# Where thirteen rounds of expert products turn their gated values on TensorE, in a one-layer token tower, with small reorderings ahead of the rounds

### Which function is being tuned?

```python
h = tok(x)                                          # 8 x 256 tokens, width 192
h = h + attn(layernorm(h))                          # 4 heads of 64
x = layernorm(h)
probs = softmax(x @ router_w)
gates, idx = top_k(probs, 2); gates /= sum(gates)
g = silu(einsum('bsd,edh->bseh', x, w_gate))        # 8 experts, hidden width 192
u = einsum('bsd,edh->bseh', x, w_up)
routed = einsum('bse,bsed->bsd', dense_g, einsum('bseh,ehd->bsed', g * u, w_down))
shared = silu(x @ ws_gate) * (x @ ws_up) @ ws_down  # hidden width 768
alpha = sigmoid(x @ sg_w + sg_b)
out = h + alpha * shared + (1 - alpha) * routed
```

### Which lines change?

TensorE's turns of the gated values of round i - 1 go from the end of round i - 1 to behind the first up product of round i, directly ahead of the turns of the sorted rows of round i + 1. ScalarE's copies of them and VectorE's low parts move with them in those engines' orders. Other edits lie ahead of the rounds: the order of ScalarE's and VectorE's work on the first two groups, fewer filling matmuls on TensorE, GpSimd's memsets and masks, tanh in place of exp for the two gates, and the order of the counting, of the slots and of the shared expert's hidden values. The core of the diff:

```diff
 ROUNDS = SLOTS // LANES
 SHARED = 768
...
-            def embed(g):
+            def embed(g, tiles=range(GT)):
                 if g:
 
-                    act.wait_ge(s_h0, GT * g)
-                for t in range(GT):
+                    act.wait_ge(s_h0, GT * (g - 1) + tiles[-1] + 1)
+                for t in tiles:
                     if t % 2 == 0:
                         act.wait_ge(s_conv, 2 * g + t // 2 + 1)
...
 
             act.wait_ge(s_msk, 16)
             embed(0)
-            embed(1)
 
             act.wait_ge(s_aw[0], 16)
             act.activation(wqk[:, 0::2, :], raw_qk[:, :, :], ACT.Copy).then_inc(s_whi, 1)
-            high_first(0)
+            embed(1, (0, 1))
             act.wait_ge(s_aw[1], 16)
             act.activation(wvg[:, 0::2, :], raw_vg[:, :, :], ACT.Copy).then_inc(s_whi, 1)
+            high_first(0)
+            embed(1, (2, 3))
             high_first(1)
             act.wait_ge(s_const, 3)
             attention(0)
...
-            shared(0, 0, 3)
-            act.wait_ge(s_diff, 1)
-            act.activation(ratio[:, :], diff[:, :], ACT.Exp).then_inc(s_exp, 1)
+            shared(0, 0, 1)
+            act.wait_ge(s_lgv, GROUPS)
             act.activation(one[:, :, 0], lg[:, :, EXPERTS], ACT.Tanh, bias=half_gb[:, 0:1],
                            scale=0.5).then_inc(s_exp, 1)
-            act.wait_ge(s_exp, 2)
-            act.activation(tmp2[:, :, 1], ratio[:, :], ACT.Copy, bias=1.0).then_inc(s_exp, 1)
+            act.wait_ge(s_exp, 1)
             act.activation(alpha[:, 1, :], one[:, :, 0], ACT.Copy, scale=-0.5, bias=0.5).then_inc(s_exp, 1)
             act.activation(alpha[:, 0, :], one[:, :, 0], ACT.Copy, scale=0.5, bias=0.5).then_inc(s_exp, 1)
-            shared(0, 3, HTILES)
+            shared(0, 1, 2)
+
+
+            act.wait_ge(s_diff, 1)
+            act.activation(lean[:, :], diff[:, :], ACT.Tanh, scale=0.5).then_inc(s_exp, 1)
+            act.wait_ge(s_exp, 4)
+            act.activation(gates[:, 0, :], lean[:, :], ACT.Copy, scale=-0.5, bias=0.5).then_inc(s_exp, 1)
+            act.activation(gates[:, 1, :], lean[:, :], ACT.Copy, scale=0.5, bias=0.5).then_inc(s_exp, 1)
+            shared(0, 2, HTILES)
...
             def gate(i, j):
+                if j == 0:
+
+                    wait(act, s_hs, (LANES + 1) * (i - 1) + 1)
                 act.wait_ge(s_gu, LANES * i + j + 1)
...
+            def high_turned(i):
+                act.wait_ge(s_hT, i + 1)
+                act.activation(hsT[:, 0, :], bank[5][:, 0:LANES * P], ACT.Copy).then_inc(s_hTc, 1)
+                for j in range(2):
+                    act.activation(tail_of(hsT[:, 2, :], j), tails_in(bank[6], j, LANES),
+                                   ACT.Copy).then_inc(s_hTc, 1)
+
             def round_(i, odd, before, more, stored=None):
                 gate(i, 0)
+                if before:
+                    high_turned(i - 1)
                 if more:
                     high_rows(i + 1, 1 - odd)
...
                 if before:
                     second_part(i - 1, 1 - odd)
-                act.wait_ge(s_hT, i + 1)
-                act.activation(hsT[:, 0, :], bank[5][:, 0:LANES * P], ACT.Copy).then_inc(s_hTc, 1)
-                for j in range(2):
-                    act.activation(tail_of(hsT[:, 2, :], j), tails_in(bank[6], j, LANES),
-                                   ACT.Copy).then_inc(s_hTc, 1)
 
...
                 round_(2 * n + 2, 0, True, True, n)
             round_(ROUNDS - 2, 1, True, True, (ROUNDS - 3) // 2)
             round_(ROUNDS - 1, 0, True, False, (ROUNDS - 3) // 2)
+            high_turned(ROUNDS - 1)
             shared(3, 0, 1)
             places(ROUNDS - 1, 0, (ROUNDS - 1) // 2)
             second_part(ROUNDS - 1, 0)
...
-                if g + 2 < GROUPS:
+                if 0 < g < GROUPS - 2:
                     next_onehot(g + 2)
                 if g == GROUPS - 1:
                     constants()
                 for m in range(4):
                     feature(g, m)
-                    if g == 0:
-
-                        if m == 0:
-                            scaled_by_gamma(1)
-                        elif m == 1:
-                            embedding_norm(1)
-                        else:
-                            gathered(1, 1, h_of(1), s_h0, (2 * m - 4, 2 * m - 3))
+                    if g == 0 and m == 0:
+                        next_onehot(2)
+                    if g == 0 and m in (1, 2):
+
+                        scaled_by_gamma(1, (2 * m - 2, 2 * m - 1))
                 if g == 0:
-                    variance(1, 1, 1e-5)
+                    embedding_norm(1)
+                    statistics(1, 1, h_of(1), 1e-5, s_h0)
                 if g >= 2:
                     statistics3(g - 2)
...
@@ -1071,14 +1079,14 @@
             gathered(1, 0, h_of(0), s_h0, first)
             variance_first(1, 0, 1e-5)
             scaled_by_gamma(0, second)
+            normed(0, first)
             embedding_norm(0, second)
-            normed(0, first)
             gathered(1, 0, h_of(0), s_h0, second)
             variance_first(1, 1, 1e-5)
+            low_first(0)
+            normed(0, second)
             dve.wait_ge(s_whi, 1)
             weights_low(0)
-            low_first(0)
-            normed(0, second)
             weights_low(1)
             low_first(1)
             gathered(0, 1, lambda t: emb[:, t, :], s_emb)
...
             normed3_last(0)
+            low3(2)
             normed3_last(1)
             logits(0)
-            low3(2)
...
-            shared_hidden(0, 3)
-
-
-            dve.wait_ge(s_exp, 4)
-            step(dve.reciprocal(tmp2[:, :, 2], tmp2[:, :, 1]))
-            dve.tensor_tensor(x3[:, :, 1], tmp2[:, :, 2], alpha[:, 1, :], ALU.mult).then_inc(s_gate, 1)
-            dve.wait_ge(s_gate, 1)
-            aside(dve.tensor_tensor(gates[:, 1, :], ratio[:, :], x3[:, :, 1], ALU.mult))
-            for k in range(2):
+            dve.wait_ge(s_exp, 5)
+            dve.tensor_tensor(x3[:, :, 1], gates[:, 0, :], alpha[:, 1, :], ALU.mult).then_inc(s_gate, 1)
+
+            def places(k):
                 step(dve.tensor_tensor(tmp2[:, :, :], tmp[:, :, :], pick[:, k, :, :].bitcast(F32), ALU.mult))
                 step(dve.tensor_reduce(pos_f[:, k, :], tmp2[:, :, :], AX.X, ALU.add))
                 dve.tensor_copy(pos[:, k, :], pos_f[:, k, :]).then_inc(s_pos, 1)
 
+            places(0)
+            shared_hidden(0, 2)
+            shared_hidden(0, 3)
+            places(1)
+            dve.wait_ge(s_exp, 6)
+            step(dve.tensor_tensor(gates[:, 1, :], gates[:, 1, :], alpha[:, 1, :], ALU.mult))
             shared_hidden(0, 4)
             shared_hidden(0, HTILES - 1)
...
+            def low_turned(i):
+                dve.wait_ge(s_hTc, 3 * i + 1)
+                dve.tensor_tensor(hsT[:, 1, :], bank[5][:, 0:LANES * P], hsT[:, 0, :].bitcast(F32),
+                                  ALU.subtract).then_inc(s_hTl, 1)
+                for j in range(2):
+                    dve.wait_ge(s_hTc, 3 * i + 2 + j)
+                    dve.tensor_tensor(tail_of(hsT[:, 2, :], j, False), tails_in(bank[6], j, LANES),
+                                      tail_of(hsT[:, 2, :], j).bitcast(F32), ALU.subtract).then_inc(s_hTl, 1)
+
             def round_(i, more, odd):
 
+                if i:
+                    low_turned(i - 1)
                 dve.wait_ge(s_kept, i + 1)
                 weighed_hidden(i, odd, 0)
...
-                dve.wait_ge(s_hTc, 3 * i + 1)
-                dve.tensor_tensor(hsT[:, 1, :], bank[5][:, 0:LANES * P], hsT[:, 0, :].bitcast(F32),
-                                  ALU.subtract).then_inc(s_hTl, 1)
...
             low_rows(0, 0)
             add_shared(2, (0, 1, 2), 6)
             for i in range(ROUNDS):
                 round_(i, i < ROUNDS - 1, i % 2)
+            low_turned(ROUNDS - 1)
...
@@ -1408,7 +1420,10 @@
                     for m in range(4):
                         pe.matmul(product_bank(m)[:, cols], wqk[:, w, m * P:(m + 1) * P], xt[:, a, cols],
                                   start=k == 0, stop=k == 4)
-                    if k == 3:
+                    if k == 0:
+                        for _ in range(FILL[2]):
+                            pe.matmul(bank[5][:, 0:D], zero[:, 0:P], zero[:, 0:D], start=True, stop=True)
+                    if k == 2:
                         transposes_first(1)
...
-            shared_up(0, 2)
-            counts(1)
+            shared_up(0, 2, between=lambda: counts(1))
             shared_up(0, 3)
             shared_up(0, 4)
             shared_up(0, 5)
...
             def up(i, j, e, odd):
                 if j == 0:
                     pe.wait_ge(s_xlo, 3 * i + 3)
+
+                    wait(pe, s_hs, (LANES + 1) * (i - 1) + 1)
                 for n, (x, w) in enumerate(pieces(xst[odd], wgu, bass.ds(e * CHUNK, CHUNK), slice(j * P, (j + 1) * P))):
```

(20 more changed lines are left out.)

### What did one profiled run look like?

The page is one execution under the profiler, slowest core; times in us unless marked ns, Lnnn a source line. Parts: engine busy times, 40 slices in busy tenths (PEclk is TensorE's granted clock), DMA queues, the critical chain, the costliest instruction groups (busy, mean ns, idle before and its releaser), DMA issues.

```text
span 278.5 us, 5252 instructions
## 1 busy us (share of the span) xinstructions
PE 260.9 (94%) x1601; PEld 235.9 (85%) x1601; DVE 191.5 (69%) x561; ACT 149.4 (54%) x386; POOL 125.5 (45%) x142
## 2 busy tenths in 40 slices
PE   1797999999999999898999999989999999999994
PEld 1785888898898889576898998989999999998893
DVE  2979998587448699776327523257899899885295
ACT  4157959829738745427403102145887888874210
POOL 0641675346336581100577777300465555566200
PEclk9999999999999999999999999999999999999999
DMA  4508996006005006100124122241343443311496
GB/s 118 209 0 259 269 231 173 0 4 171 0 2 161 8 4 215 40 2 0 43 86 130 57 74 86 74 98 45 105 125 104 120 124 112 89 68 63 136 336 248
DMA packets 22876, 29.15 MB, mean 105 GB/s; under 512 B 5010, under 2 KB 17579, under 8 KB 22852
## 3 DMA queue, kind: packets, MB, share of 16 engines
q1 hardware_dynamic: 19190, 21.76, 28.1%
q0 software_dynamic: 3408, 7.02, 7.3%
q10 hardware_dynamic: 254, 0.08, 0.1%
HBM read 16.38 MB, written 12.46 MB: 104 GB/s over the span
## 4 chain that ended last, share of the span: by engine, by line
PE 62%; DVE 13%; DMA 6%; issue 6%; POOL 5%; ACT 4%; SPq 1%; POOLq 1%; ACTq 0%; DVEq 0%
PE bank L1668 12%; PE bank L1518 7%; PE bank L1441 5%; PE bank L1434 5%; PE bank L1367 4%; PE bank L1535 4%; POOL sorted_x L548 4%; PE bank L1351 4%; PE bank L1451 3%; DMA wgu<-routed 3%; PE bank L1690 3%; PE bank L1688 2%; PE bank L1365 2%; PE bank L1660 2%; PE bank L1675 2%
## 5 line engine op out<-in xcount | busy, mean ns | idle before, releaser
L557 POOL DMA_INDIRECT routed<-ys,dest x39 | 37.9, 972 | 45.2 <-DVE ys L1254 37.3
L1518 PE MATMUL bank<-x3t,wgu 128*128 128x512 f32 x240 | 57.4, 394 | 0.8 <-DVE hid L983 0.8
L1518 PEld LDWEIGHTS bank<-x3t,wgu 128*128 128x128 f32 x240 | 44.5, 188 | 10.3 <-DVE hid L983 1.2
L548 POOL DMA_INDIRECT sorted_x<-x,pos x32 | 32.8, 1024 | 30.0 <-DVE pos L1176 19.8
L701 ACT ACTIVATE sg<-bank 128x512 f32<-128x512 f32 x24 | 14.3, 597 | 50.4 <-PE bank L1518 50.3
L983 DVE TENSOR_TENSOR hid<-bank,sg 128x512 f32<-128x512 f32 x24 | 16.6, 690 | 31.5 <-ACT sg L701 22.3
L1535 PE MATMUL bank<-wsdn,hid 128*128 128x192 f32 x192 | 32.4, 326 | 0.1
L1535 PEld LDWEIGHTS bank<-wsdn,hid 128*128 128x128 f32 x192 | 31.4, 190 | 0.9 <-issue 0.6
L486 POOL TENSOR_TENSOR wgu<-stage,wgu 128x768 fp32r<-128x768 f32 x12 | 22.0, 1858 | 9.8 <-DVE xt L888 9.5
L1668 PE MATMUL bank<-wgu,xst_even 128*128 x105 | 21.6, 348 | 0.1
L1367 PE MATMUL bank<-vp,sT 128*128 128x65 f32 x128 | 19.5, 275 | 0.0
(11 more groups left out here) (202 smaller groups left out, 566.7 us busy)
## 6 DMA issues: line engine op xcount, KB each, us to landing
stage<-w_gu_dram SPq DMA_DIRECT2D x12, 384.0 KB, 3.8
sorted_x<-empty SPq DMA_DIRECT2D x6, 582.0 KB, 11.4
wgu<-routed SPq DMA_DIRECT2D x8, 384.0 KB, 6.4
xs<-sorted_x SPq DMA_DIRECT2D x26, 97.0 KB, 2.0
stage<-w_dn_dram SPq DMA_DIRECT2D x4, 384.0 KB, 4.5
out_dram<-h SPq DMA_DIRECT2D x3, 384.0 KB, 4.6
xs<-sorted_x SPq DMA_DIRECT2D x13, 65.0 KB
routed<-ys,dest POOLq DMA_INDIRECT x39, 2.3
```

Of the source, the lines that this page charges most:

```text
L548: pool.indirect_dma_start(out=sorted_x, out_offset=bass.IndirectOffsetOnAxis(ap=pos[:, k, t:t + 1].bitcast(U32), axis=0), in_=x3[:, t, :], ...
L557: pool.indirect_dma_start(out=routed, out_offset=bass.IndirectOffsetOnAxis(ap=dest[:, odd, KEPT[j]:KEPT[j] + 1].bitcast(U32), axis=0), in_ ...
L1518: mm = pe.matmul((shared_bank, up_bank)[k](g, m)[:, :], w, x, start=n == 0, stop=n == 4)
```

### How long did it take before?

| what | value |
|---|---|
| median of three runs | 279.6 us (279.55 to 279.92) |
| the profiled execution, and its span | 280.28 us, 278.5 us |
| TensorE, busy and share of the span | 260.9 us, 94% |
| VectorE | 191.5 us, 69% |
| ScalarE | 149.4 us, 54% |
| GpSimd | 125.5 us, 45% |
| chain that ended last, by engine | PE 62%, DVE 13%, DMA 6%, issue 6%, POOL 5%, ACT 4% |
| L1668, up products of the rounds, both halves | 21.6 + 18.8 us busy |

### What happened to the run time?

Change in run time: +3.3%.

The changed kernel takes 288.0 us (287.96 to 291.12, four runs) where the kernel before takes 279.6 us in the same comparison: ratio 1.033, 95% interval 1.026 to 1.040. It is 8.4 us slower. Its profiled execution took 287.98 us, with a span of 286.2 us.

A forecast was written before the change was run, and what follows sets the result against it. The prediction took TensorE to bound the rounds before, and the loop through the turn, lengthened by the first up product, to bound them after: 279.6 - 1.7 + 6.8 = about 284.7 us, between 281.5 and 287.2.

The forecast's parts named there:

- TensorE bounds the rounds before: Thirteen rounds: TensorE busy 57.15 of 57.20 us, with 50.73 us of work on VectorE and 46.13 on ScalarE.
- The loop, and its end at the bank of the sorted rows: Each round: turn, copies, low parts, weighing, next rows' low parts, 4.43 us; only then the down product's last lane may start.
- The round of 4.43 + 0.48 + 0.83 = 5.74 us: Rounds that turn and fetch rows: with the first up product inside the loop, some 0.6 us more than 5.11 us.
- slack: Kernel before: sorted rows' low parts end at 214.98, the down product's last lane started at 215.18, so 0.20 us.
- 6.8 us: Amount added for the eleven rounds that both turn and fetch rows, given as +6.5 to +7 us.
- The last round was counted at nothing: The forecast's increase covers only the eleven rounds that both turn and fetch rows; no term for the last round.
- The edits ahead of the rounds: Before the rounds: TensorE idles less at 20.0 to 26.8, much returns as later VectorE waits; 1.7 us allowed in all.
- the counting stage: Ahead of the rounds: it loses an activation's change of function, part of the 1.7 us allowed.
- The way to the other side, 277 us: Whole kernel: low parts early enough, transposes save about 0.1 us a round, front gives 1.7 us; faster by over 0.2%: 0.12.
- 0.1 us a round for ten adjacent transposes: TensorE's turns in each round: ten transposes side by side save about 0.1 us, one condition for 277 us.

### Why was the prediction right in its direction and mechanism and too low in its size?

The main cause of the slowdown is a dependency loop that the move lengthened: eleven rounds of 5.87 us in place of 5.11 us are 8.28 us, nearly the whole of the 8.4 us by which the kernel became slower. In each round the gated values' turn is followed by ScalarE's copies, by VectorE's low parts of them, by the weighing of one lane and by the low parts of the next sorted rows; the last lane of the down product may then write the bank those rows leave, and only behind it comes the next round. Before, the loop had almost no slack in a 5.11 us round. The move put the first up product, 0.88 us of weight loads, inside it, and the round became 5.87 us. With the turn alone put back, and all other edits kept, the kernel took 279.1 us instead of 288.0, and with the move alone on the kernel before it took 289.7 against 280.2.

**TensorE bounds the rounds before: right.** It was busy 57.15 of 57.20 us there. What the prediction added, that the loop stood close behind TensorE's own work as a second bound, decided the case.

**The loop, and its end at the bank of the sorted rows: right.** The prediction had the last lane of the down product wait until VectorE has made the low parts of the sorted rows, because it writes the bank they are read from. In each of eleven rounds TensorE waits for those low parts in the down product. With VectorE weighing the first lane behind them instead of ahead of them, and nothing removed, they came 0.33 us earlier behind the turn; that shortened the round to 5.63 us and the kernel to 285.8 us. Giving the lanes their banks in another order, so that one more lane follows the wait, lengthened the round to 6.32 us and the kernel to 295.6 us. If the down product had waited for its own operand, the low parts of the gated values, neither would have changed.

**The round of 4.43 + 0.48 + 0.83 = 5.74 us: too short by 0.13 us.** The three terms are the time from the turn to the end of the rows' low parts, the last lane, and the first up product. The failed step is the 0.20 us between the end of VectorE's low parts and the lane's load, which the prediction took for slack and dropped from the sum. Where TensorE really waits there, its load starts 0.13 to 0.14 us behind the end of the VectorE instruction, and did so in the kernel with VectorE's other order and in the one with the lanes' other banks too: this part is a price of the hand-over and not slack. The true slack was 0.20 - 0.14 = 0.06 us. The three terms came out at 4.46, 0.39 and 0.88 us, together 5.73 us: each was off by up to 0.09 us, and that they cancel is luck. For the eleven rounds the prediction put in 6.8 us (0.63 us eleven times is 6.9), and 8.28 us were measured: 1.5 us of the miss.

**The last round was counted at nothing, without a reason: wrong.** It and the turn behind it took 5.72 us instead of 4.56. One turn, 0.59 us, lies there in addition. The round that lost it, the first, became no shorter (5.96 us between the first up products of rounds 0 and 1 both before and after), because TensorE waits there for VectorE to read the shared expert's product: it idled 0.89 us there, where it had idled 0.31 us before, as the second of these rows of the changed kernel's timeline shows.

```profile
189.01 0.42 DVE L1214 SCALAR_TENSOR_TENSOR h<-bank,alpha,h 128x192 f32<-128x192 f32 x1 [0.93 <-PE bank L1552]
189.56 0.82 PEld L1686 LDWEIGHTS bank<-wgu,xst_odd 128*128 128x128 f32 x5 [0.89 <-issue]
```

The other 0.57 us come from a wait of 0.61 us in the last round's down product. No sorted rows follow there, so here the wait is for the gated values' low parts: VectorE's L1271 ends at 257.74, and the load of the product starts 0.14 us behind it.

```profile
257.00 0.74 DVE L1271 TENSOR_TENSOR hsT<-bank,hsT 64x256 fp32r<-64x256 f32 x2
...
257.88 0.19 PEld L1706 LDWEIGHTS bank<-wdn,hsT 128*128 128x128 f32 x1 [0.61 <-issue]
```

**The edits ahead of the rounds: 1.7 us were allowed, 1.1 us came.** By the chains of waits the second group's first product started 1.02 us earlier (38.98 to 37.96), the shared expert's second up product 0.30 us later (120.90 to 121.20), and the shared down products 0.89 us earlier (134.29 to 133.40). So the middle stretch lost more than the first had gained, and the counting stage, which the prediction named as well, gave 1.19 us. With tanh for exp the two loads of ScalarE's function table that stood there (ACT_TABLE_LOAD, 1.28 us each) are gone; that they are the whole of the gain was not tried. The medians give 1.1 us for all these edits (280.2 to 279.1, the latter with the turn put back), with an interval that reaches zero.

**The way to the other side, 277 us: it did not come.** It needed low parts that arrive early enough, and weight loads of the down product waited 22 times in the rounds. Its other term, 0.1 us a round for ten adjacent transposes, was also too large: their loads took 1.16 us together, where the two groups of five had taken 0.59 and 0.61 us.

The three misses add up: 1.5 us of the round, 1.2 us of the last round and 0.6 us ahead of the rounds are 3.3 us, and the time was 288.0 us against 284.7 predicted, above the range that ended at 287.2. This sum goes by medians; the spans of the profiled executions differ by 0.7 us less, and which stretch holds these 0.7 us stays open.

### What carries over to other kernels?

Before moving work on the busiest engine, write down the loop from each hand-over of a round back to itself and compare it with the round, even where that engine shows no idle time: work put inside a loop costs, in every round, its length less the slack, here 0.76 us for an up product of 0.83 us. Slack is the gap between producer and consumer less what the hand-over takes where the consumer really waits, here 0.14 us; read that from a row with a wait. Work taken out of one round is a gain only where that round has no wait of its own behind it, and moved work comes again at the last round.

### What did the runs show of the hardware?

GpSimd seems to hold up VectorE here for whole instructions. In the changed kernel GpSimd's three weight subtractions stand in a row, from 100.96 to 106.34 us; before, they were spaced out between its masks, the last from 103.29 to 105.11. Four equal VectorE instructions behind one another took 1.29 us before:

```profile
103.29 1.82 POOL L486 TENSOR_TENSOR wgu<-stage,wgu 128x768 fp32r<-128x768 f32 x1
...
104.81 1.29 DVE L933 TENSOR_SCALAR x<-h,mean,rstd 128x192 f32<-128x192 f32 x4
```

and 3.92 us in the changed kernel, beside GpSimd's row of three:

```profile
100.96 5.38 POOL L486 TENSOR_TENSOR wgu<-stage,wgu 128x768 fp32r<-128x768 f32 x3
...
103.13 3.92 DVE L943 TENSOR_SCALAR x<-h,mean,rstd 128x192 f32<-128x192 f32 x4
```

The first of the four lasted 1.54 us (from 103.13) and the second 1.87 us (from 104.59), where the median of this line is 0.38. GpSimd had started an instruction shortly before each of them, at 102.74 and 104.51, and each ended 0.12 us behind GpSimd's. A row of the kernel before looks the same: VectorE's L859 on 128x4 took 1.31 us and ended 0.03 us behind GpSimd's, where the changed kernel, with GpSimd idle, needs 0.17 us for it.

```profile
100.39 1.81 POOL L486 TENSOR_TENSOR wgu<-stage,wgu 128x768 fp32r<-128x768 f32 x1
...
100.92 1.31 DVE L859 TENSOR_SCALAR var_eps<-mv 128x4 f32<-128x4 f32 x1
```

Not every instruction was held up: beside the same row of three, VectorE's low parts of x3t, which read a bank, took 0.68 and 0.69 us, as before.

TensorE then waits 1.73 us for VectorE's next products, and this is where the middle stretch lost its lead: VectorE's work of this group began 1.01 us earlier than before (94.89, from 95.90), and TensorE's load behind the wait 0.35 us later (108.33, from 107.98). The row of three comes from the edits of GpSimd's order, which put the subtractions behind all eight masks. The kernel with the move alone kept the old order, and there the first two of the four took 0.42 and 0.37 us. The Trainium skill, page "SBUF — State Buffer", section "Who interferes with whom", describes such a thing: an instruction like VectorE's tensor_scalar can run in a mode that uses the port pair shared with GpSimd, and whichever of the two issues first keeps the pair for its whole instruction. The trace agrees in the duration, 1.87 us beside GpSimd instructions of 1.8 us; no run here changed GpSimd's order alone, so the cause is argued and not shown.

Between the end of a VectorE instruction and the start of the TensorE weight load that waited for it lay 0.13 to 0.14 us in six pairs read in this document: five in the down product, and the up product of round 1 in the changed kernel (189.43 to 189.56). Where two waits stand in front of one load and the second ends last, it was 0.23 to 0.24 us: the first lane in the kernel with the free bank last (212.92 to 213.15), and the first up product in the kernel with the rows' low parts first (212.01 to 212.25). Two cases are too few for a rule.
